# Unpacking 4-bit zero points once into a DRAM table instead of once per weight piece, in the last gated layer of a fused decoder

**Profile.** The page is one execution under the profiler, slowest core; times in us unless marked ns, Lnnn a source line. Parts: engine busy times, 40 slices in busy tenths (PEclk is TensorE's granted clock), DMA queues, the critical chain, the costliest instruction groups (busy, mean ns, idle before and its releaser), DMA issues. The chain is left out here.

```text
span 1297.4 us, 34332 instructions; the slowest of 8 cores (1273.4 to 1297.4 us)
## 1 busy us (share of the span) xinstructions
PE 1071.7 (83%) x14970; PEld 677.4 (52%) x14970; DVE 989.5 (76%) x1465; ACT 655.7 (51%) x964; POOL 381.7 (29%) x301
## 2 busy tenths in 40 slices
PE   5789999988999889993899999976628997956577
PEld 3456666655666666662444444434415665624464
DVE  3998888846788788875776479989973696979764
ACT  2555555565565566542222279879932553423221
POOL 1465555532324433442000022214620011114420
PEclk9898888888889899876799999996758997977589
DMA  6111111130122211101210033262428368411100
GB/s 150 50 51 50 51 50 34 49 101 19 48 74 67 74 58 44 37 19 50 58 41 9 1 106 96 93 185 97 154 58 240 101 200 224 136 27 53 53 11 17
DMA packets 55441, 98.50 MB, mean 76 GB/s; under 512 B 14492, under 2 KB 17660, under 8 KB 53916
## 3 DMA queue, kind: packets, MB, share of 16 engines
q1 hardware_dynamic: 55292, 96.31, 25.3%
HBM read 75.58 MB, written 20.71 MB: 74 GB/s over the span
## 5 line engine op out<-in xcount | busy, mean ns | idle before, releaser
L1836 PE MATMUL f0g_ps_w<-f0x_xqT,f0u_wgu 128*128 128x512 f16 (+1 forms) x1056 | 233.3, 381 | 6.1 <-ACT f0g_up L1898 4.7
L1836 PEld LDWEIGHTS f0g_ps_w<-f0x_xqT,f0u_wgu 128*128 128x128 f16 (+1 forms) x1056 | 105.6, 101 | 129.1 <-ACT f0g_up L1898 7.7
L1457 POOL TENSOR_TENSOR a_pr<-a_pr,a_cross_rs 128x1024 f32<-128x1024 f32 x32 | 60.5, 1910 | 152.2 <-DVE a_cross_rs L1322 152.2
L2115 POOL TENSOR_SCALAR f_inner<-f0g_gate_count,f0g_gate_par 128x512 f32<-128x512 uint16 (+1 forms) x44 | 33.7, 767 | 216.0 <-ACT f0g_gate_count L1888 216.0
L1154 ACT ACTIVATE a_pr<-a_sc 128x1024 f32<-128x1024 f32 x32 | 33.8, 1058 | 108.2 <-DVE a_sc L1312 108.0
L941 PEld LDWEIGHTS a_ps_s<-a_kp,a_full 32*64 32x64 f32 x4096 | 73.6, 148 | 26.4 <-issue 26.2
L941 PE MATMUL a_ps_s<-a_kp,a_full 32*64 32x32 f32 x4096 | 78.6, 231 | 8.6 <-issue 8.6
L825 PE MATMUL a_ps_qkv<-a_w_all,f0w_wd 128*128 128x256 f16 (+1 forms) x384 | 79.6, 368 | 7.1 <-DVE f0w_wd L57 7.1
L1308 DVE TENSOR_REDUCE a_cross_mx<-a_ps_s 128x32 f32<-128x1024 f32 x32 | 39.1, 1222 | 45.7 <-PE a_ps_s L941 45.6
L1877 ACT ACTIVATE f_inner<-f0g_ps_w 128x512 f32<-128x512 f32 (+1 forms) x44 | 26.2, 597 | 90.9 <-PE f0g_ps_w L1836 90.9
L2001 DVE TENSOR_REDUCE f0g_gate_ends<-f_inner 128x1 f32<-128x512 f32 (+1 forms) x44 | 30.1, 684 | 46.0 <-ACT f_inner L1877 45.8
(11 more groups left out here) (338 smaller groups left out, 2688.1 us busy)
## 6 DMA issues: line engine op xcount, KB each, us to landing
up_scratch<-f0g_up SPq DMA_DIRECT2D x40, 256.0 KB, 2.8
f0x_xqT<-up_scratch SPq DMA_DIRECT2D x10, 1024.0 KB, 4.8
x_after<-a_xn SPq DMA_DIRECT2D x32, 256.0 KB, 2.2
h_stage<-in_latent_q SPq DMA_DIRECT2D x8, 1024.0 KB, 9.0
h_stage<-in_latent_o SPq DMA_DIRECT2D x8, 1024.0 KB, 8.5
a_xt<-in_x SPq DMA_DIRECT2D x16, 256.0 KB, 3.5
a_xt<-x_after SPq DMA_DIRECT2D x16, 256.0 KB, 2.8
f0u_xg<-x_after SPq DMA_DIRECT2D x16, 256.0 KB, 2.9
```

What stands on the lines that cost most here:

```text
L1457: nc.gpsimd.tensor_tensor(part, part, cross.per_row(cross.rs, g).unsqueeze(2).broadcast_to([P, 2 * cross.SLOTS, cross.SPAN]), ALU.mult).th ...
L1836: mm = pe.matmul(ps_w[0:r, bank, :], wgu[:, a, m, c, it * P:it * P + r], xqT[:, g, b, c, :], start=(c, a, b) == products[0], stop=(c, a, b ...
```

**Starting point.**

| | us |
|---|---|
| median of 3 timed runs | 1300.22 |
| lowest, highest | 1296.6, 1373.37 |
| profiled execution, slowest core, first to last instruction | 1297.4 |
| fastest core of the same execution | 1273.4 |

**Task.**

```python
def dequant_gptq(qweight, scales, zeros, groupsize):
    # qweight [K//8, N] int32 (8 nibbles along K), scales [G, N] fp16,
    # zeros [G, N//8] int32 (8 nibbles along N); returns [K, N] float32
    q = qweight[k // 8, :] >> (k % 8 * 4)[:, None] & 15
    z = zeros[:, n // 8] >> (n % 8 * 4)[None, :] & 15
    s = scales.astype(jnp.float32)
    zp = (z.astype(jnp.float32) + 1.0) * s
    g = k // groupsize
    return q.astype(jnp.float32) * s[g] - zp[g]
```

**Modification.** The zero words of gate, up and down are loaded once, compactly (43, 43 and 44 partitions of 16 words). VectorE takes them apart with 16 small operations, turns them into fp16 with 2 more, and SyncE stores them to three DRAM tables. This stands in the latent attention ahead of its first softmax. For each piece SyncE then loads the row of that table, broadcast over the partitions as fp16, in the place of the packed words; the eight VectorE operations for each piece are gone. The row of zero points has two buffers of fp16, where it had one of int32.

```diff
-        self.zeros = s.sb("zeros", [P, 2, INTER // 8], I32)
+        self.z_words = s.sb("z_words", [44, 3, 16], I32)
+        self.z_codes = s.sb("z_codes", [44, 3, P], I32)
+        self.z_halves = s.sb("z_halves", [44, 3, P], F16)
-        self.z = s.sb("z", [P, INTER], I32)
+        self.z = s.sb("z", [P, 2, INTER], F16)
...
+    def load_zeros(self, sp):
+        for e, (name, rows) in enumerate(self.KEPT_ZEROS):
+            sp.dma_start(self.z_words[0:rows, e, :], self.w[f"{name}_z"].rearrange("g n -> (g n)").rearrange("(p k) -> p k", k=16)
+                         ).then_inc(self.z_words_in, 16)
+
+    def zeros(self, dve):
+        dve.wait_ge(self.z_words_in, 48)
+        for rows, at in ((43, slice(0, 2)), (44, slice(2, 3))):
+            for j in range(8):
+                nc.vector.tensor_scalar(self.z_codes[0:rows, at, :].rearrange("p e (k j) -> p e k j", j=8)[:, :, :, j],
+                                        self.z_words[0:rows, at, :], 4 * j, 15, ALU.logical_shift_right, ALU.bitwise_and
+                                        ).then_inc(self.z_codes_ready, 1)
+        dve.wait_ge(self.z_codes_ready, 16)
+        nc.vector.tensor_copy(self.z_halves[0:43, 0:2, :], self.z_codes[0:43, 0:2, :]).then_inc(self.z_halves_ready, 1)
+        nc.vector.tensor_copy(self.z_halves[0:44, 2, :], self.z_codes[0:44, 2, :]).then_inc(self.z_halves_ready, 1)
+
+    def store_zeros(self, sp):
+        sp.wait_ge(self.z_halves_ready, 2)
+        for e, (name, rows) in enumerate(self.KEPT_ZEROS):
+            sp.dma_start(self.z_flat[name].rearrange("(p k) -> p k", k=P), self.z_halves[0:rows, e, :]).then_inc(self.z_stored, 16)
+        sp.wait_ge(self.z_stored, 48)
+
+    def load_zeros_of(self, sp, m):
+        name, lo, hi, n, r = self.pieces[m]
+        b, width = m % 2, (hi - lo) * n
+        sp.dma_start(self.z[0:r, b, 0:width], self.z_flat[name][lo * n:hi * n].unsqueeze(0).broadcast_to([r, width])
+                     ).then_inc(self.loaded[b], 16)
...
     def codes(self, dve, m):
         nc.vector.tensor_scalar(q, q, self.nibble[0:r, :], 15, ALU.logical_shift_right, ALU.bitwise_and).then_inc(self.q_ready, 1)
-        for j in range(8):
-            last = nc.vector.tensor_scalar(z.rearrange("p (m j) -> p m j", j=8)[:, :, j], self.zeros[0:r, b, 0:width // 8], 4 * j, 15,
-                                           ALU.logical_shift_right, ALU.bitwise_and)
-        last.then_inc(self.z_ready, 1)
...
     # attend1, SyncE
                 unpack.start(sp)
+                unpack.load_zeros(sp)
                 for m in range(2):
-                    unpack.load(sp, m)
+                    unpack.load_codes(sp, m)
                 for m in range(pieces.AHEAD, len(pieces.order)):
                     pieces.load(sp, m)
+                    if m == 3:
+                        unpack.store_zeros(sp)
+                        for n in range(2):
+                            unpack.load_zeros_of(sp, n)
...
     # attend1, VectorE
                 pieces.low(dve, "q", 1)
+                unpack.zeros(dve)
                 softmax(1)
```

More of the change, by code:

```diff
@@ L2243, in __init__ @@
         self.q_ready = s.sem("q_ready")
-        self.z_ready = s.sem("z_ready")
+        self.z_words_in = s.sem("z_words_in")
+        self.z_codes_ready = s.sem("z_codes_ready")
+        self.z_halves_ready = s.sem("z_halves_ready")
+        self.z_stored = s.sem("z_stored")
+        self.z_flat = {name: nc.dram_tensor(f"zeros_of_{name}", (rows * n,), F16).ap()
+                       for name, rows, n in (("gate", DC, INTER), ("up", DC, INTER), ("down", IT, D))}
         self.diff = s.sem("diff")
@@ L2258, in start, with load_codes @@
         sp.dma_start(self.nibble[:, :], self.k["nibble"]).then_inc(self.consts, 16)
-    def load(self, sp, m):
+    KEPT_ZEROS = (("gate", 43), ("up", 43), ("down", 44))
+    def load_zeros(self, sp):
[3 more added lines that the diff above has]
+    def zeros(self, dve):
+        nc = self.nc
+        dve.wait_ge(self.z_words_in, 48)
[12 more added lines that the diff above has]
+        sp.wait_ge(self.z_stored, 48)
+    def load(self, sp, m):
+        self.load_codes(sp, m)
+        self.load_zeros_of(sp, m)
+    def load_zeros_of(self, sp, m):
[3 more added lines that the diff above has]
+                     ).then_inc(self.loaded[b], 16)
+    def load_codes(self, sp, m):
         name, lo, hi, n, r = self.pieces[m]
@@ L2269, in load @@
             sp.dma_start(self.q[0:r, b, (t - lo) * n:(t - lo + 1) * n], src).then_inc(self.loaded[b], 16)
-        for dst, src in ((self.zeros[0:r, b, 0:width // 8], self.w[f"{name}_z"]), (self.scale[0:r, b, 0:width], self.w[f"{name}_s"])):
-            sp.dma_start(dst, src[lo:hi, :].rearrange("g n -> (g n)").unsqueeze(0).broadcast_to([r, dst.shape[1]])
-                         ).then_inc(self.loaded[b], 16)
+        sp.dma_start(self.scale[0:r, b, 0:width], self.w[f"{name}_s"][lo:hi, :].rearrange("g n -> (g n)").unsqueeze(0).broadcast_to([r, width])
+                     ).then_inc(self.loaded[b], 16)
     def values(self, dve, m):
@@ L2281, in codes @@
         b, width = m % 2, (hi - lo) * n
-        q, z = self.q[0:r, b, 0:width], self.z[0:r, 0:width]
+        q = self.q[0:r, b, 0:width]
         dve.wait_ge(self.loaded[b], self.arrived(m))
         nc.vector.tensor_scalar(q, q, self.nibble[0:r, :], 15, ALU.logical_shift_right, ALU.bitwise_and).then_inc(self.q_ready, 1)
-        for j in range(8):
-            last = nc.vector.tensor_scalar(z.rearrange("p (m j) -> p m j", j=8)[:, :, j], self.zeros[0:r, b, 0:width // 8], 4 * j, 15,
-                                           ALU.logical_shift_right, ALU.bitwise_and)
-        last.then_inc(self.z_ready, 1)
     def scaled_values(self, dve, m):
@@ L2293, in scaled_values @@
         b, width = m % 2, (hi - lo) * n
-        q, z, full = self.q[0:r, b, 0:width], self.z[0:r, 0:width], self.full[0:r, 0:width]
+        q, z, full = self.q[0:r, b, 0:width], self.z[0:r, b, 0:width], self.full[0:r, 0:width]
         dve.wait_ge(self.q_ready, m + 1)
-        dve.wait_ge(self.z_ready, m + 1)
         if m >= 1:
```

**Predicted.** VectorE and TensorE nearly level in the latent attention, VectorE bounding the second cross attention, TensorE mostly the gated part: 2 + 6.4 + 1.8 = 10.2 us off 1300.2 us gives 1290 us, between 1282 and 1299 us.

**After the run.** The edit saved 0.67% of the run time.

| | before | after |
|---|---|---|
| median, 20 timed runs each | 1296.48 us | 1289.46 us |
| ratio after / before, 95% interval | | 0.9933 (0.991 to 0.9957) |
| profiled execution, first to last instruction, slowest core | 1297.4 us | 1281.9 us |
| second comparison, 23 and 12 runs, another series | 1302.41 us | 1300.26 us |
| its ratio, 95% interval | | 1.0003 (0.9944 to 1.0061) |

The account below looks back on a forecast made before the run.

Parts of the forecast that it names:

- 10.2 us of gain: Whole kernel: 2 us in the latent attention, 6.4 in the second cross attention, 1.8 in the gated part, 0.8%.
- the term of the second cross attention: VectorE has hardly a gap, so removed time counts in full: 1.42, twice 1.22 and 2.5 us, sum 6.4 us.
- The 4.88 us: Second cross attention, last piece's zero operations: four times its sister, looks like waiting for GpSimd; 2.5 us counted as gain.
- The latent attention: Early units give up to 3.3 us, less 1 us for larger loads and 0.5 us for new operations: net 2 us.
- three early units: Latent attention, units up to about 1070 us: they follow VectorE, each gives back at most TensorE's idle 1.1 us, together 3.3.
- the later ones: Latent attention, units after about 1070 us: they wait for transfers (8.81 us in one place) or follow TensorE, and give nothing.
- The price of the loads: Latent attention: 352 KB of fp16 zero points a piece instead of 88 KB, beside late 1 MB weight loads, costs 1 us.
- the added traffic tripled: Way to the other side: tripled zero traffic and SyncE's store wait delay latent attention weights, GpSimd holds VectorE; ends at 1306 us.
- the 18 new operations: Latent attention: these small operations fit into VectorE's idle 2.17 us ahead of the first softmax; 0.5 us charged.
- The gated part: TensorE's one wait of 1.9 us on VectorE has two sets of 1.23 us ahead; 1.8 us counted, third set free.

**Why the prediction was right in total and wrong in its largest term.**

**The total.** Forecast was 1290 us and 10.2 us of gain; measured were 1289.46 us and a ratio to the kernel before of 0.9933 (0.991 to 0.9957), then 1.0003 (0.9944 to 1.0061) in a second series. The stages show about half of the 10.2 us: 2.0 us in the second cross attention, about 1.0 us in the gated part (59.5 us in the profiled executions with its zero operations, 58.2 to 58.7 us without) and 2.3 us in the latent attention on cores with a high granted clock, 5.3 us together. That the forecast time was met within 1 us is luck: it started from a median of 1300.2 us, where 20 runs gave 1296.5 us, and the gain that the stages show is half the one forecast.

**The main cause of the outcome** is that VectorE's removed 20 us stood for the most part beside something else that set the pace, and only about 5 us of them on the chain. In the second cross attention this is shown: two sets of operations, 2.4 us of work, made the stage's whole gain, as with them alone left out it took 78.4 us instead of 80.5. Two others, 6.3 us of work, made none: with those alone left out it took 80.5 us, and the 4.88 us of the larger set turned into a wait of 5.32 us. In the latent attention 10 us of operations went and 2.3 us came back; there, at the high clock, the units were no shorter than the 14.7 us that TensorE's own work takes, and one early unit took these 14.7 us in both kernels.

**The step that failed: the term of the second cross attention**, set at 6.4 us and measured at 2.0. The prediction said that VectorE has hardly a gap in that stage and that removed time therefore counts in full. VectorE was indeed busy 34.1 of 35 us in a stretch of it, but this doesn't say that it sets the end. It does at the sets of pieces 8 and 9 (the pieces of weights are numbered 0 to 13, and each had one set of eight operations), whose 1.22 us each gave about 1.0 us. At piece 7 VectorE waited 0.20 us for TensorE's next queries before and 1.46 us after: its 1.42 us became a wait. At piece 10, VectorE's next step needs the norms, these stand behind a transpose on TensorE, this behind GpSimd's scaling of 2.25 us, and the scaling is released by the reciprocal that stands ahead of the zero operations. 5.81 us pass from the start of the scaling to VectorE's next step in both kernels (1208.84 to 1214.65 us and 1193.68 to 1199.49 us of the span). The rows to read were the releasers on the next operation and what had released them, not the busy share.

**The 4.88 us** of the last set were read as waiting for GpSimd, and the trace bears that out: eight operations of the same size took 1.22 us elsewhere, and here GpSimd was at work from 1208.84 to 1213.18 us. The longest of all these operations took 2224 ns against a median of 315. The Trainium skill, page "GPSIMD Engine Reference", section "Specifications", says that GpSimd shares its SBUF interfaces with VectorE and contends with some kinds of its instructions; this case's trace agrees as far as the times go, 4.88 us beside GpSimd's work and 1.22 us otherwise. The prediction took 2.5 of the 4.88 us as gain, though, and it was none: what is stretched by GpSimd here lies beside a chain that runs through GpSimd and is covered by it.

**The latent attention**, set at net 2 us, came out at 2.3 us (163.1 to 160.8 us, means of 18 and 12 cores with a high granted clock; the cores of one kernel lie up to 13 us apart). The size was met, but not by the steps forecast. The forecast was that three early units give back TensorE's idle 1.1 us each and that the later ones give nothing. Measured, the two units that had this idle time together took 31.9 us before and 32.7 us after: with the operations left out and the packed words still loaded they took 30.1 us, and the larger row loads took the gain back through waits for the weights, as far as four cores of that kernel can tell. The gain came elsewhere: 1.9 us between the fifth and the seventh unit, where TensorE's wait for the next queries fell from 5.2 to 3.5 us, and 1.0 us at the end of the stage (30.0 to 29.0 us), where the last piece's operations delayed GpSimd and with it the stage's normalization.

The price of the loads in this stage was set at 1 us; without the row loads the stage was 3.8 us shorter on cores with a high clock, 2.0 us when only executions of one series are compared. The forecast called the added traffic tripled in one place; it is fourfold, 352 KB in the place of 88 KB for a wide piece. That the 18 new operations hide in a gap of 2.17 us came true. What was not foreseen is that a core may run this stage at a granted clock of 0.81 nearly throughout. Then TensorE was busy in every one of 60 us looked at, the stage took 175.5 us before and 177.1 us after, and the taking away of VectorE's work shows no gain.

**The gated part**, set at 1.8 us, gave about 1.0: the wait of 1.9 us fell to 0.8, while VectorE's remaining operations, the subtraction and the scaling of about 1.2 us each, still stand ahead of TensorE's release.

**What stays open.** The medians of the first series differ by 7.0 us and the stages by 5.3 us. How much of the rest is the change isn't shown. Entry into the latent attention is the same in both kinds of kernel (979.1 and 979.5 us), and the latent attention alone differs by 12 us and more between cores by its clock, so the share of cores at a high or a low clock moves a comparison by more than the change does. Open is also whether the size or the number of the zero point loads sets their price: packed loads, a quarter as large, gave TensorE shorter waits (4.7 us in sum against 6.0 us) and no shorter stage.

**What to carry to other kernels.**

A busy share near 100% in a stage doesn't make each operation of that engine worth its time. For each operation that goes, find what the engine's next wait needs and whether that chain was released ahead of the operation; if so, the operation is free and its removal turns into a wait. The Trainium skill, page "Perfetto Trace Analysis", section "Optimization Strategy", has the same order of work: find the gaps of the engine in question and what blocks it, then look at what updates that semaphore. Where a change is worth less than what the clock moves, compare stages by core and by granted clock instead of whole runs: here the second cross attention agreed within 0.6 us over 8 cores, and the time of the whole kernel before varied by about 20 us from run to run.

**What the runs showed of the hardware.**

Inside the dense units of the latent attention TensorE's granted clock was 1.00 (the level of 2.4 GHz) on some cores and 0.81 on others, for the same code, over stretches of 60 us. Over one execution's whole stage cores 0, 1, 4 and 5 had a mean of 0.79 or 0.80 and cores 2, 3, 6 and 7 of 0.91 to 0.94; the stage took 174.7 to 178.0 us on the first and 160.2 to 165.3 us on the others. It happened to kernels with and without the zero operations.

On the cores at 1.00 the mean of the stage is lower, as it also holds stretches near 0.5. One of them followed a long wait. In the kernel before, TensorE waited 8.81 us for ScalarE, until 1092.54 us. It was then busy throughout the next 13 us, at a mean granted clock of 0.54, mostly the level of 1.2 GHz (columns: stretch, its length, busy time and count of PE, PEld, DVE, ACT, POOL, then the granted clock, DMA share, GB/s):

```profile
1093.00:1106.00 13.00, 13.00 (x57) 9.43 (x57) 7.65 (x16) 6.72 (x8) 2.79 (x1) 0.54 0.41 141
```

The unit that follows had no wait of this kind and took 20.8 us, where others on the same core took 14.7 us. So this wait cost more than its own length.

The Trainium skill, page "TensorE: Matmul & The Clock Gate", Part 1, states a peak-current limit that takes a whole die to 13/16 of the clock, which is 81.2%, once three of its cores run dense matmuls. The value agrees with 0.81; the reach doesn't, since here cores 0 and 1 of a die had it and cores 2 and 3 did not, and the measurement decides.
